# The last chunk of a convolution and gated recurrence taken as two halves

## The chip, the cores and the metric

One core of a Trainium2 chip runs the kernel. The metric is the device time in microseconds (us); times before are the median of three runs. The engines are TensorE (PE in the profile; its weight loads are PEld), VectorE (DVE), ScalarE (ACT), GpSimd (POOL) and SyncE (SP), which issues DMAs.

## The reference

2048 tokens with 128 features pass an embedding, a block with a convolution and a gated recurrence, a mixture of 8 experts, a linear state-space layer and a mixture of 16 routed and 2 shared experts. The change touches the second block alone:

```python
l1 = xn @ W1 + b1
l2 = xn @ W2 + b2
c = _conv1d(l1.T, dw_w, dw_b, (4, 4))      # 128 channels to 128, 9 taps, over positions
l1 = _conv1d(c, pw_w, pw_b, (0, 0)).T
r = sigmoid(l1 @ Wr + br)
i = sigmoid(l1 @ Wi + bi)
log_a = -8.0 * softplus(lam) * r
a = exp(log_a)
b = sqrt(1.0 - exp(2.0 * log_a)) * (i * l1)
h[t] = a[t] * h[t - 1] + b[t]              # along all positions
x1 = h * gelu(l2) + skip
```

What follows (a norm, a gated MLP, and the blocks behind it) needs x1.

## The kernel before, in words

The two convolutions are merged into one with 9 taps (w_conv). Activations of this block are held feature-major: 128 partitions are features, the free axis holds the 2048 positions in order. They are worked in four chunks of 512 positions (GC = 512, NG = 4), a PSUM bank each. Each engine runs its own instruction stream in the order written, and engines meet through semaphores. BankQueue (L70) is a list of keys known ahead that alternates two PSUM banks: fill lets TensorE wait until the entry two places before was emptied, full lets the reader wait for the entry, taken waits until it was emptied.

TensorE's loop over chunks (L1331 to L1346): nine matmuls of w_conv against the padded input lpad, shifted by one position each, add up one chunk of the convolution in the bank ("lx", c). Behind the third of these nine for chunk c, it waits until VectorE has copied chunk c - 1 out, and issues the projections of chunk c - 1 for the gates r and i, into ("r", c - 1) and ("i", c - 1). A fifth turn of the loop has only the projections of the last chunk. Between the taps of the first chunks stand small products that a later layer needs (ssm_between). All matmuls are issued in the helper mm, so their records have its line, L1238, and each fp32 matmul of this stage shows as two records. Transposes have L1245 or, behind the recurrence, L1354.

ScalarE's loop over chunks (L590 to L602), for each chunk: sigmoid of r and of i (L597), two exponentials of r (L599, L600, into ra and rb), and the square root of 1 - rb (L602), which adds the third to decay_ready. The three functions are in three tables, and a table load stands ahead of each change of function:

```python
for key, dst, b in (("r", rg, "br"), ("i", ig, "bi")):
    src = ma.full(act, (key, c))
    nc.scalar.activation(dst[:, s], src, ACT.Sigmoid, bias=column(b)).then_inc(ma.emptied, 1)
ma.taken(act, ("r", c))
nc.scalar.activation(ra[:, s], rg[:, s], ACT.Exp, scale=lamv[:, 8:9]).then_inc(decay_ready, 1)
nc.scalar.activation(rb[:, s], rg[:, s], ACT.Exp, scale=lamv[:, 9:10]).then_inc(decay_ready, 1)
act.wait_ge(decay_ready, 3 * c + 2)
nc.scalar.activation(rb[:, s], rb[:, s], ACT.Sqrt, scale=-1.0, bias=1.0).then_inc(decay_ready, 1)
```

VectorE: take_lx(c) (L902) copies chunk c of the convolution out of PSUM and adds the bias. recur(c) (L889 to L897) multiplies ig by lx as soon as i is there (L893), waits for the chunk's square root, multiplies by rb (L895), and runs the scan (L897), which starts from the last value of the chunk before. The order is written out (L905 to L918), with other work of VectorE between the chunks: take_lx(0), take_lx(1), centre_experts, recur(0), split_b2 (L876), take_lx(2), recur(1), take_lx(3), recur(2), recur(3). Behind it stand four products of the recurrence with gelu(l2) (L922), which read the positions with a stride of 16, so each needs all chunks. TensorE transposes each (L1354), VectorE adds skip (L929) and releases x1_ready; ScalarE's norms (L607) and GpSimd's additions (L457, L458) start from that, and VectorE's scaling of rows (L939) follows.

Further on the prediction names L1390 to L1404 (the shared bias rows), the shared experts (L1590), and the routed experts' turns over 79 tiles (L1607 and L1238).

Of the kernel before, what the change touches and what calls it, by code (L numbers as in the profile page):

```python
# [25 lines left out]
T = 2048  # L26
NT = T // P
GT = 4
NG = NT // GT
GC = GT * P  # L30
TAPS0 = 3
K = 9
# [11 lines left out]
SQD = float(P) ** 0.5  # L44
SCAN = ((1, 4), (4, 4), (16, 8))
POW_LEVELS = 10


COLS = ["g", "b1", "b2", "dw_b", "pw_b", "bi", "br", "lam", "bm1_0", "bm1_1", "bm1_2", "bm1_3",
# [53 lines left out]
def lm_tower_kernel(nc, ids, table, consts, cols, rows, attn_w, dw_w, wm1, wm2, moe_wg, moe_w1, moe_w2,  # L103
                    moe_beta, ssm_a, ssm_bT, ssm_c, ssm_d, ssm_wiT, ssm_woT, gate_wT, ffn_w1, ffn_w2, ffn_b1, ffn_b2,
                    consts_bf, slot_consts, rows_dram, sums_dram, out):
    with ExitStack() as ctx:
# [11 lines left out]
        w_attn = sb("w_attn", [P, 5, P])  # L118
        w_conv = sb("w_conv", [P, K, P])
        b_conv = sb("b_conv", [P, 1])  # L120
# [41 lines left out]
        lpad = sb("lpad", [P, T + 2 * HALO])  # L162
        early = sb("early", [P, 4, T])
        gl, lx, rg, ig = (early[:, n, :] for n in range(4))
# [87 lines left out]
        def xin(n):  # L252
# [10 lines left out]
        ssm_bank = [bank[2], bank[3], bank[6], bank[7]]  # L263

        G, I = range(NG), range(NT)
        tr = BankQueue(nc, ctx, "transposed", bank[0:2],
                       [("xT_a", g) for g in G] + [("xT_b", g) for g in G] + [("xT_c", g) for g in G]
                       + [("combT0", g) for g in G] + [("beta0", g) for g in G] + [("xT_d", g) for g in G] + [("uT", g) for g in G]
                       + [("xT_e", g) for g in G] + [("list",)] + [("combT1", g) for g in G])
        ma = BankQueue(nc, ctx, "for_act", bank[2:4],  # L270
                       [("l2", g) for g in G] + [(w, c) for c in G for w in ("r", "i")]
                       + [("hid0", g, e) for g in G for e in range(E0)]
                       + [("hid1", g, e, f) for g in G for e in range(SHARED) for f in range(FC)])
        def ssm_keys(lo, hi):
# [2 lines left out]
                keys += [("q", i)] + ([("pow", i)] if i < POW_LEVELS else [])  # L277
            return keys

        mv_keys = [(w, n) for n in range(3) for w in ("l1", "taps")] + [("l1", 3)] + [("lx", c) for c in G]  # L280
        mv_keys += [("wm1", g, m) for g in G for m in range(MULT)]
        mv_keys += [("local", g) for g in G] + [("scan", k) for k in range(len(SCAN))] + [("logit1", g) for g in G]
        mq = BankQueue(nc, ctx, "for_dve", bank[4:6], mv_keys)
# [216 lines left out]
        def _(act):  # L500
# [86 lines left out]
            ssm_copies(14, NT)  # L587
            extra_copies(1)
            act.wait_ge(lam_dve, 4)
            for c in G:  # L590
                if c == 1:
                    extra_copies(2)
                    extra_copies(3)
                s = slice(c * GC, (c + 1) * GC)
                for key, dst, b in (("r", rg, "br"), ("i", ig, "bi")):
                    src = ma.full(act, (key, c))
                    nc.scalar.activation(dst[:, s], src, ACT.Sigmoid, bias=column(b)).then_inc(ma.emptied, 1)  # L597
                ma.taken(act, ("r", c))
                nc.scalar.activation(ra[:, s], rg[:, s], ACT.Exp, scale=lamv[:, 8:9]).then_inc(decay_ready, 1)  # L599
# [4 lines that stand above are left out]
            for g in G:  # L604
# [6 lines left out]
                s = slice(g * GT, (g + 1) * GT)  # L611
# [4 lines left out]
            for g in G:  # L616
                for m in range(MULT):
                    n = g * MULT + m
                    src = mq.full(act, ("wm1", g, m))
# [38 lines left out]
            for i in I:  # L658
                g, j = i // GT, i % GT
                if i == 1:  # L660
                    for c in G:
                        src = tr.full(act, ("combT0", c))
# [86 lines left out]
        def _(dve):  # L749
# [138 lines left out]

            def recur(c):  # L889

                s = slice(c * GC, (c + 1) * GC)
                ma.taken(dve, ("i", c))
                link(nc.vector.tensor_tensor(ig[:, s], ig[:, s], lx[:, s], ALU.mult))  # L893
                dve.wait_ge(decay_ready, 3 * (c + 1))
                link(nc.vector.tensor_tensor(ig[:, s], ig[:, s], rb[:, s], ALU.mult))  # L895
                before = lx[:, c * GC - 1:c * GC] if c else 0.0
                link(nc.vector.tensor_tensor_scan(lx[:, s], ra[:, s], ig[:, s], before, ALU.mult, ALU.add))  # L897


            def take_lx(c):  # L900
                src = mq.full(dve, ("lx", c))
                nc.vector.tensor_scalar(lx[:, c * GC:(c + 1) * GC], src, b_conv[:], None,  # L902
                                        ALU.add).then_inc(mq.emptied, 1)

            normalise(h, skip, V_A, 0, scale=rstd, signal=False)  # L905
# [9 lines left out]
            recur(1)  # L915
            take_lx(3)
            recur(2)
            recur(3)  # L918
            prod = rg
            for g in G:  # L920
                s = slice(g * GT, (g + 1) * GT)
# [314 lines left out]
        def _(pe):  # L1236
            def mm(out_, lhsT, rhs, start=True, stop=True):
                return nc.tensor.matmul(out_, lhsT, rhs, start=start, stop=stop)  # L1238
# [89 lines left out]
            branch(0)  # L1328
            branch(1)
            mq.taken(pe, ("l1", NG - 1))  # L1330
            for c in range(NG + 1):  # L1331
                for k in range(K):
                    if c == 0 and k in (4, 8):
                        branch(k // 4 + 1)
                    if c < NG:
                        dst = mq.fill(pe, ("lx", c)) if k == 0 else dst
                        ins = mm(dst, w_conv[:, k, :], lpad[:, c * GC + k:c * GC + k + GC], k == 0, k == K - 1)
                        if k == K - 1:
                            ins.then_inc(mq.filled, 1)
                    ssm_between(c, k)  # L1340
                    if c >= 1 and k == 2:

                        mq.taken(pe, ("lx", c - 1))
                        x = lx[:, (c - 1) * GC:c * GC]
                        mm(ma.fill(pe, ("r", c - 1)), w_attn[:, 4, :], x).then_inc(ma.filled, 1)
                        mm(ma.fill(pe, ("i", c - 1)), w_attn[:, 3, :], x).then_inc(ma.filled, 1)  # L1346

            tm.taken(pe, ("ext2",))
            for g in G:
                pe.wait_ge(prod_ready, g + 1)  # L1350
                dst = tm.fill(pe, ("pT", g))
                for j in range(GT):
                    i = g * GT + j
# [351 lines left out]
```

## Time and profile before

| | us |
|---|---|
| median of 3 runs | 601.68 |
| lowest, highest | 600.45, 602.93 |
| the profiled execution's own time | 603.55 |
| its span in the profile | 601.5 |
| TensorE busy | 487.8 (81%) |
| VectorE busy | 332.1 (55%) |
| ScalarE busy | 286.4 (48%) |
| mean granted clock of TensorE | 0.883 of full |

The profile is of one execution. All stretches are in us from the start of its span, and the execution's own time is 2.05 us longer than the span. A matmul's record is the time from its start to the modelled end of its result, so neighbouring records overlap, and a merged line (xN) gives the time from the first start to the last end. The chain of waits is followed back from the last instruction to what released it each time, so it shows what set the end; the share of busy time of an engine doesn't.

### The profile page before, as it was taken

To read this page: it belongs to the slowest core of one execution; us is meant where nothing else is said; L and a number is where in the kernel's file an instruction comes from. 1 tells how busy PE (TensorE), PEld (TensorE's weight loads), DVE (VectorE), ACT (ScalarE), POOL (GpSimd) and SP (SyncE) were. 2 spreads that over 40 slices of the span, in tenths; PEclk is the share of its full clock that TensorE was granted. 3 is DMA by queue.
4 is the path that set the end of the run, shared out by engine and by line. 5 is a ranking of instruction groups with operands and counts; after the bars stand their busy time and mean duration, and the time that the engine had idled before them with its cause. 6 is when DMAs were issued, how large, how long until landed. Compare 5 with 4: busy or idle time off the path is not lost.

```text
span 601.5 us, 10365 instructions
## 1 busy us (share of the span) xinstructions
PE 487.8 (81%) x2968; PEld 374.7 (62%) x2968; DVE 332.1 (55%) x1123; ACT 286.4 (48%) x906; POOL 187.0 (31%) x192
## 2 busy tenths in 40 slices
PE   5669983389799898754998397999899999999940
PEld 4434531256646666653657164668899999999940
DVE  1751475936543697899268937101355555555516
ACT  4452676454246486651203853341355556665520
POOL 6500000600000000000300001777567777777750
PEclk9979997599779898876897887998699999999975
DMA  6550000000000000068000010222111222111128
GB/s 203 153 172 0 2 0 0 1 0 1 1 1 1 0 2 0 2 279 349 1 1 2 1 79 6 61 59 60 45 47 53 58 57 54 55 55 55 54 72 318
DMA packets 11713, 35.44 MB, mean 59 GB/s; under 512 B 4721, under 2 KB 5451, under 8 KB 11147
## 3 DMA queue, kind: packets, MB, share of 16 engines
q1 hardware_dynamic: 5451, 20.23, 9.1%
q0 software_dynamic: 6208, 14.55, 8.6%
q8 instruction: 26, 0.43, 0.3%
q14 instruction: 28, 0.23, 0.1%
HBM read 27.36 MB, written 7.41 MB: 58 GB/s over the span
## 4 chain that ended last, share of the span: by engine, by line
PE 63%; DVE 21%; ACT 9%; issue 2%; DMA 2%; SPq 1%; POOL 1%; DVEq 0%; POOLq 0%
PE pst L1238 48%; PE pst L1590 5%; DVE sb_x_row L780 3%; PE pst L1419 2%; DVE sb_bn L766 2%; ACT sb_sq L645 2%; PE pst L1473 2%; ACT sb_lpad L713 2%; DVE sb_early L1005 2%; DMA sb_late<-ys 1%; PE pst L1607 1%; ACT sb_work L635 1%; DVE sb_h L1026 1%; DVE sb_x_row L939 1%; DVE sb_late L1026 1%
## 5 line engine op out<-in xcount | busy, mean ns | idle before, releaser
L743 ACT ACTIVATE sb_sq<-pst,sb_b1T 128x128 f32<-128x128 f32 x316 | 90.5, 369 | 71.8 <-PE pst L1238 71.8
L1238 PE MATMUL pst<-sb_xT,sb_zc 128*128 128x128 f32 x632 | 86.2, 280 | 2.0 <-DVE sb_xT L1209 1.9
L1238 PE MATMUL pst<-sb_work,sb_sq 128*128 x632 | 84.5, 277 | 0.5 <-DVE sb_x_row L1213 0.5
L477 POOL DMA_INDIRECT sb_area<-rows,sb_row_list x56 | 54.5, 973 | 96.9 <-DVE sb_row_list L1175 80.2
L1238 PEld LDWEIGHTS pst<-sb_xT,sb_zc 128*128 128x128 f32 x632 | 78.7, 196 | 3.2 <-issue 2.3
L1238 PE MATMUL pst<-sb_xT,sb_w_e 128*128 128x512 f32 x128 | 69.3, 673 | 13.1 <-ACT sb_late L703 10.6
L1238 PEld LDWEIGHTS pst<-sb_work,sb_sq 128*128 128x128 f32 x632 | 77.7, 194 | 0.7 <-issue 0.7
L486 POOL DMA_INDIRECT ys<-sb_area,sb_dest_list x56 | 55.2, 985 | 23.4 <-issue 12.8
L465 POOL TENSOR_TENSOR sb_h<-sb_h,sb_row 128x512 f32<-128x512 f32 x4 | 4.9, 1267 | 170.7 <-DVE sb_x_row L780 170.7
L1207 DVE COPY sb_zc<-sb_early 128x512 f32 x79 | 36.1, 457 | 36.1 <-issue 29.3
L1238 PEld LDWEIGHTS pst<-sb_xT,sb_w_e 128*128 128x128 f32 x128 | 24.6, 214 | 42.7 <-ACT sb_late L703 21.4
L1245 PE MATMUL pst<-sb_ident,sb_x_row 128*128 128x128 f32 x96 | 22.3, 381 | 32.2 <-DVE sb_x_row L780 16.6
L645 ACT ACTIVATE sb_sq<-pst 128x128 f32<-128x128 f32 x128 | 33.6, 280 | 24.4 <-DVE sb_early L1005 24.4
L1419 PEld LDWEIGHTS pst<-sb_w_e,sb_work 128*128 128x128 f32 x256 | 37.9, 212 | 4.2 <-issue 2.6
L1245 PEld LDWEIGHTS pst<-sb_ident,sb_x_row 128*128 128x128 f32 x96 | 15.2, 194 | 38.1 <-DVE sb_x_row L780 15.4
L703 ACT ACTIVATE sb_late<-pst,sb_b1T 128x512 f32<-128x512 f32 x32 | 21.7, 686 | 34.9 <-PE pst L1238 34.4
L1419 PE MATMUL pst<-sb_w_e,sb_work 128*128 128x128 f32 x256 | 38.0, 297 | 0.0
L1213 DVE TENSOR_SCALAR sb_area<-pst,sb_area 128x128 f32<-128x128 f32 x56 | 19.7, 351 | 29.2 <-PE pst L1238 29.1
L1238 PE MATMUL pst<-sb_lpad,sb_w_conv 128*128 128x512 f32 x72 | 34.5, 610 | 0.0
L1590 PEld LDWEIGHTS pst<-sb_w_e,sb_late 128*128 128x128 f32 x256 | 30.9, 198 | 3.9 <-issue 3.9
L1005 DVE TENSOR_TENSOR sb_early<-pst,sb_row 128x512 f32<-128x512 f32 x32 | 22.0, 686 | 16.2 <-PE pst L1419 16.2
L1590 PE MATMUL pst<-sb_w_e,sb_late 128*128 128x128 f32 x256 | 30.8, 281 | 0.0
(279 smaller groups left out, 845.9 us busy)
## 6 DMA issues: line engine op xcount, KB each, us to landing
sb_work<-in_ffn_w SPq DMA_DIRECT2D x1, 4096.0 KB, 13.5
sb_early<-in_ffn_w SPq DMA_DIRECT2D x1, 4096.0 KB, 12.4
sb_late<-ys SPq DMA_DIRECT2D x4, 512.0 KB, 6.7
sb_row<-in_rows SPq DMA_DIRECT2D x1, 1216.0 KB, 7.1
rows<-sb_x_row SPq DMA_DIRECT2D x1, 1152.0 KB, 4.2
sb_w_e<-in_moe_w SPq DMA_DIRECT2D x2, 512.0 KB
sb_w_e<-in_ffn_w SPq DMA_DIRECT2D x2, 512.0 KB, 3.9
sb_xT<-ys SPq DMA_DIRECT2D x2, 512.0 KB, 7.9
```

The lines of the kernel that those rows point to most:

```text
L477: pool.indirect_dma_start(out=xin(n), out_offset=None, in_=rows_dram[0:T, :], in_offset=bass.IndirectOffsetOnAxis(ap=row_list[:, n:n + 1], ...
L486: pool.indirect_dma_start(out=ys_dram, out_offset=bass.IndirectOffsetOnAxis(ap=dest_list[:, n:n + 1], axis=0), in_=xin(n)[:, 0:P], in_offs ...
L645: ins = nc.scalar.activation(sq[:, half, q * P:(q + 1) * P], y0_of(n)[:, q * P:(q + 1) * P], ACT.Square, accum_out=ss[:, i, e:e + 1])
L703: nc.scalar.activation(hid1[:, n % 2, f, :], src, ACT.Gelu, bias=b1T[:, b:b + 1]).then_inc(ma.emptied, 1)
L743: ins = nc.scalar.activation(hT[:, n % 2, f, :], bank[4 + n % 2][:, f * P:(f + 1) * P], ACT.Gelu, bias=b1T[:, bass.ds(e * FC + f, 1)])
L1005: nc.vector.tensor_tensor(z_of(n), y0_of(n), spread_row(ROW_GAMMA + 4 * (n % 2), 4), ALU.mult).then_inc(y0_scaled, 1)
L1207: nc.vector.tensor_copy(w1_in[:, n % 2, :], w_e1_all[:, bass.ds(expert[n] * FH, FH)])
L1213: nc.vector.tensor_scalar(xin(n)[:, 0:P], bank[6 + n % 2][:, 0:P], xin(n)[:, bass.ds(expert[n] + R_COMB, 1)], None, ALU.mult).then_inc(ry_ ...
L1238: return nc.tensor.matmul(out_, lhsT, rhs, start=start, stop=stop)
L1245: ins = nc.tensor.transpose(dst[:, j * P:(j + 1) * P], xn[:, g * GT + j, :], ident[:])
L1419: ins = nc.tensor.matmul(dst[:, q * P:(q + 1) * P], hid0[:, (i // GT) % 2, e, (i % GT) * P:(i % GT + 1) * P], w_e2[:, e, :], start=False, ...
L1590: ins = nc.tensor.matmul(dst[:, j * P:(j + 1) * P], hid1[:, n % 2, f, j * P:(j + 1) * P], w_sh2[:, e, f * P:(f + 1) * P], start=(e == 0 an ...
```

## The change

The constant CHUNKS lists five chunks: three of 512 positions, and the last 512 as two of 256. ScalarE, VectorE and TensorE loop over these instead of over four groups. The bank queues for_act and for_dve get the keys of a fifth chunk. VectorE's order gets take_lx(4) between recur(2) and recur(3), and recur(4) at the end.

```diff
--- before.py
+++ after.py
@@ -44,6 +44,9 @@
 SQD = float(P) ** 0.5
 SCAN = ((1, 4), (4, 4), (16, 8))
 POW_LEVELS = 10
+
+
+CHUNKS = ((0, GC), (GC, 2 * GC), (2 * GC, 3 * GC), (3 * GC, 3 * GC + GC // 2), (3 * GC + GC // 2, T))
 
 
 COLS = ["g", "b1", "b2", "dw_b", "pw_b", "bi", "br", "lam", "bm1_0", "bm1_1", "bm1_2", "bm1_3",
@@ -263,12 +266,13 @@
         ssm_bank = [bank[2], bank[3], bank[6], bank[7]]
 
         G, I = range(NG), range(NT)
+        C = range(len(CHUNKS))
         tr = BankQueue(nc, ctx, "transposed", bank[0:2],
                        [("xT_a", g) for g in G] + [("xT_b", g) for g in G] + [("xT_c", g) for g in G]
                        + [("combT0", g) for g in G] + [("beta0", g) for g in G] + [("xT_d", g) for g in G] + [("uT", g) for g in G]
                        + [("xT_e", g) for g in G] + [("list",)] + [("combT1", g) for g in G])
         ma = BankQueue(nc, ctx, "for_act", bank[2:4],
-                       [("l2", g) for g in G] + [(w, c) for c in G for w in ("r", "i")]
+                       [("l2", g) for g in G] + [(w, c) for c in C for w in ("r", "i")]
                        + [("hid0", g, e) for g in G for e in range(E0)]
                        + [("hid1", g, e, f) for g in G for e in range(SHARED) for f in range(FC)])
         def ssm_keys(lo, hi):
@@ -277,7 +281,7 @@
                 keys += [("q", i)] + ([("pow", i)] if i < POW_LEVELS else [])
             return keys
 
-        mv_keys = [(w, n) for n in range(3) for w in ("l1", "taps")] + [("l1", 3)] + [("lx", c) for c in G]
+        mv_keys = [(w, n) for n in range(3) for w in ("l1", "taps")] + [("l1", 3)] + [("lx", c) for c in C]
         mv_keys += [("wm1", g, m) for g in G for m in range(MULT)]
         mv_keys += [("local", g) for g in G] + [("scan", k) for k in range(len(SCAN))] + [("logit1", g) for g in G]
         mq = BankQueue(nc, ctx, "for_dve", bank[4:6], mv_keys)
@@ -587,13 +591,13 @@
             ssm_copies(14, NT)
             extra_copies(1)
             act.wait_ge(lam_dve, 4)
-            for c in G:
+            for c in C:
                 if c == 1:
                     extra_copies(2)
                     extra_copies(3)
-                s = slice(c * GC, (c + 1) * GC)
+                s = slice(*CHUNKS[c])
                 for key, dst, b in (("r", rg, "br"), ("i", ig, "bi")):
-                    src = ma.full(act, (key, c))
+                    src = ma.full(act, (key, c))[:, 0:s.stop - s.start]
                     nc.scalar.activation(dst[:, s], src, ACT.Sigmoid, bias=column(b)).then_inc(ma.emptied, 1)
                 ma.taken(act, ("r", c))
                 nc.scalar.activation(ra[:, s], rg[:, s], ACT.Exp, scale=lamv[:, 8:9]).then_inc(decay_ready, 1)
@@ -888,18 +892,19 @@
 
             def recur(c):
 
-                s = slice(c * GC, (c + 1) * GC)
+                s = slice(*CHUNKS[c])
                 ma.taken(dve, ("i", c))
                 link(nc.vector.tensor_tensor(ig[:, s], ig[:, s], lx[:, s], ALU.mult))
                 dve.wait_ge(decay_ready, 3 * (c + 1))
                 link(nc.vector.tensor_tensor(ig[:, s], ig[:, s], rb[:, s], ALU.mult))
-                before = lx[:, c * GC - 1:c * GC] if c else 0.0
+                before = lx[:, s.start - 1:s.start] if c else 0.0
                 link(nc.vector.tensor_tensor_scan(lx[:, s], ra[:, s], ig[:, s], before, ALU.mult, ALU.add))
 
 
             def take_lx(c):
                 src = mq.full(dve, ("lx", c))
-                nc.vector.tensor_scalar(lx[:, c * GC:(c + 1) * GC], src, b_conv[:], None,
+                lo, hi = CHUNKS[c]
+                nc.vector.tensor_scalar(lx[:, lo:hi], src[:, 0:hi - lo], b_conv[:], None,
                                         ALU.add).then_inc(mq.emptied, 1)
 
             normalise(h, skip, V_A, 0, scale=rstd, signal=False)
@@ -915,7 +920,9 @@
             recur(1)
             take_lx(3)
             recur(2)
+            take_lx(4)
             recur(3)
+            recur(4)
             prod = rg
             for g in G:
                 s = slice(g * GT, (g + 1) * GT)
@@ -1328,22 +1335,24 @@
             branch(0)
             branch(1)
             mq.taken(pe, ("l1", NG - 1))
-            for c in range(NG + 1):
+            for c in range(len(CHUNKS) + 1):
+                lo, hi = CHUNKS[c] if c < len(CHUNKS) else (T, T)
                 for k in range(K):
                     if c == 0 and k in (4, 8):
                         branch(k // 4 + 1)
-                    if c < NG:
-                        dst = mq.fill(pe, ("lx", c)) if k == 0 else dst
-                        ins = mm(dst, w_conv[:, k, :], lpad[:, c * GC + k:c * GC + k + GC], k == 0, k == K - 1)
+                    if c < len(CHUNKS):
+                        dst = mq.fill(pe, ("lx", c))[:, 0:hi - lo] if k == 0 else dst
+                        ins = mm(dst, w_conv[:, k, :], lpad[:, lo + k:hi + k], k == 0, k == K - 1)
                         if k == K - 1:
                             ins.then_inc(mq.filled, 1)
                     ssm_between(c, k)
                     if c >= 1 and k == 2:
 
                         mq.taken(pe, ("lx", c - 1))
-                        x = lx[:, (c - 1) * GC:c * GC]
-                        mm(ma.fill(pe, ("r", c - 1)), w_attn[:, 4, :], x).then_inc(ma.filled, 1)
-                        mm(ma.fill(pe, ("i", c - 1)), w_attn[:, 3, :], x).then_inc(ma.filled, 1)
+                        at, end = CHUNKS[c - 1]
+                        x = lx[:, at:end]
+                        mm(ma.fill(pe, ("r", c - 1))[:, 0:end - at], w_attn[:, 4, :], x).then_inc(ma.filled, 1)
+                        mm(ma.fill(pe, ("i", c - 1))[:, 0:end - at], w_attn[:, 3, :], x).then_inc(ma.filled, 1)
 
             tm.taken(pe, ("ext2",))
             for g in G:
```

## Rows read from the trace of the kernel before

**Rows 1.** the page, part 1: busy us (share of the span), xinstructions
```profile
PE 487.8 (81%) x2968; PEld 374.7 (62%) x2968; DVE 332.1 (55%) x1123; ACT 286.4 (48%) x906; POOL 187.0 (31%) x192
```
**Rows 2.** chain of waits, 84 to 128 us: start us, us, what
```profile
85.06 7.15 PE pst L1238 x16
...
92.31 0.76 DVE sb_early L902
...
95.84 1.28 ACT L599
...
97.14 0.72 ACT sb_late L599
...
99.78 0.64 ACT sb_late L602
...
100.51 0.70 DVE sb_early L895
...
101.24 1.30 DVE sb_early L897
...
102.56 3.81 DVE sb_early L922 x4
```
**Rows 3.** timeline of ScalarE: start us, us, what [idle before <- releaser]
```profile
64.51 1.26 ACT L597 ACTIVATE sb_early<-pst,sb_col 128x512 f32<-128x512 f32 x2
...
69.73 0.63 ACT L602 ACTIVATE sb_late<-sb_late 128x512 f32<-128x512 f32 x1
...
91.73 0.63 ACT L602 ACTIVATE sb_late<-sb_late 128x512 f32<-128x512 f32 x1
92.38 1.28 ACT L597 ACT_TABLE_LOAD   x1
94.28 0.69 ACT L597 ACTIVATE sb_early<-pst,sb_col 128x512 f32<-128x512 f32 x1 [0.62 <-PE pst L1238]
95.14 0.69 ACT L597 ACTIVATE sb_early<-pst,sb_col 128x512 f32<-128x512 f32 x1 [0.17 <-PE pst L1238]
```
**Rows 4.** timeline of TensorE, last convolution and shared expert
```profile
86.88 5.32 PE L1238 MATMUL pst<-sb_lpad,sb_w_conv 128*128 128x512 f32 x12
...
405.27 7.31 PE L1590 MATMUL pst<-sb_w_e,sb_late 128*128 128x128 f32 x64
```
**Rows 5.** groups by form: xcount | busy us, mean ns | idle before
```profile
L743 ACT ACTIVATE sb_sq<-pst,sb_b1T 128x128 f32<-128x128 f32 x316 | 90.5, 369 | 71.8 <-PE pst L1238 71.8
...
L703 ACT ACTIVATE sb_late<-pst,sb_b1T 128x512 f32<-128x512 f32 x32 | 21.7, 686 | 34.9 <-PE pst L1238 34.4
...
L897 DVE TENSOR_TENSOR_SCAN sb_early<-sb_late,sb_early 128x512 f32<-128x512 f32 x4 | 5.1, 1270 | 0.1
...
L893 DVE TENSOR_TENSOR sb_early<-sb_early 128x512 f32<-128x512 f32 x4 | 2.7, 686 | 0.4 <-ACT sb_early L597 0.2
...
L882 DVE TENSOR_TENSOR sb_xT<-sb_row,sb_area 128x1024 f32<-128x1024 f32 x1 | 1.2, 1204 | 0.0
```
**Rows 6.** stretches: us, busy of each engine, PEclk (1.00 is 2.4 GHz)
```profile
99.00:100.00 1.00, 0.00 (x0) 0.00 (x0) 0.00 (x0) 0.99 (x2) 0.00 (x0) 0.55 0.00 0
122.00:123.00 1.00, 1.00 (x3) 0.47 (x2) 0.00 (x0) 0.94 (x2) 0.00 (x0) 0.50 0.00 0
123.00:124.00 1.00, 1.00 (x3) 0.19 (x1) 0.00 (x0) 1.00 (x1) 0.00 (x0) 1.00 0.00 0
416.00:418.00 2.00, 2.00 (x14) 2.00 (x13) 0.69 (x1) 0.00 (x0) 1.52 (x2) 0.63 0.29 69
```
**Rows 7.** the chain of waits from 404 to 440 us
```profile
415.43 6.22 PE pst L1238 x32
...
426.44 3.41 PE pst L1238 x16
...
432.08 1.79 PE pst L1238 x16
```

## The prediction

> **What bounds the kernel now.** I read the page first, for the share of each engine: TensorE is busy 81% of the span and ScalarE only 48%, so on average a change that gives ScalarE more to do looks free [rows 1]. The average is of no use here, since the change touches one stage of 40 us. So I read next the chain that ended last, in that stage [rows 2]. Up to 92.2 us it runs over TensorE's convolution of the last chunk, then VectorE's copy out of it, the two gate projections, and from 95.14 us on over ScalarE: sigmoids, a table load, two exponentials, a table load, the square root. From there it goes to VectorE: a multiplication and the scan, and then the four products of L922, which read all positions strided and so can't begin before the last scan is done (102.56 us). Everything behind is released by those products. An end of the last scan that comes later by some amount moves what follows by as much.
>
> Then I read ScalarE's own order of time, to see how near it is to binding before 95 us [rows 3]. The square root of the chunk before ends at 92.36, the load of the sigmoid table fills 92.38 to 93.66, and the last chunk's first sigmoid starts at 94.28. It waited 0.62 us for its projection, and the second waited 0.17 more. So ScalarE is within 0.8 us of being the bound of the last chunk already. For each chunk it loads three tables of 1.28 us, sigmoid, exponential and square root, whatever the chunk's size: with nothing to wait for, a chunk takes 5.85 us (64.51 to 70.36) and 1.30 us for the load ahead of it.
>
> **The change, part by part.** TensorE: nine more convolution matmuls and two more projections, with half the columns in all that belong to the last 512 positions. Each matmul is two records here. A record of 512 columns takes 5.32 / 12 = 0.44 us [rows 4], one of 128 columns in the late shared expert 7.31 / 64 = 0.11 us [rows 4], a quarter, so there is no floor in between, and I take 0.22 us for 256. The convolution's sum stays the same. Walked through from 85.06, where the projections of chunk 2 are released in both kernels [rows 2]: these end at 86.9, chunk 3 (its first half) is convolved at 86.9 + 12 x 0.22 = 89.5, VectorE copies it out by about 90.1 (0.76 less 0.26, and the handover), three steps of chunk 4 run meanwhile to 90.9, and both projections of chunk 3 end at 91.8. That is ahead of 93.68, when ScalarE can take them: 1.9 us of cover. If the halves cost TensorE the full 0.44 us, the projections of chunk 3 would end near 96.7 and add some 3 us; that is the upper end, and the 128-column row speaks against it.
>
> VectorE: one more copy out, one more set of two multiplications and a scan. The copy of chunk 4 is queued behind the recurrence of chunk 2, whose second multiplication waits for the square root that ends at 92.36. That recurrence is then done at 92.46 + 0.72 + 1.29 = 94.5, the convolution of chunk 4 at 91.8 + 12 x 0.22 = 94.4, the copy at 95.0, and the projections of chunk 4 at 96.0. TensorE, and behind it ScalarE, wait for that copy; ScalarE asks for it at 99.79, so it is covered by 3.8 us. Without that cover it would cost what the recurrence takes. The recurrence of chunk 3 (two multiplications, a scan) lies between 95 and 100 us, where VectorE idles.
>
> ScalarE: this is the term that counts. An activation with half the columns doesn't take half the time. Gelu, which like the sigmoid reads PSUM and adds a bias column, takes 686 ns for 512 columns and 369 for 128 [rows 5]: 0.83 ns a column, so 256 columns less save 0.21 us. Five activations (two sigmoids, two exponentials, a root) save 1.06, and a half chunk takes 5.85 - 1.06 = 4.79 us. From 92.38: load to 93.68, chunk 3 to 98.47, load to 99.79, chunk 4 to 104.58. Before, the last root ended at 99.78 + 0.63 = 100.41. So ScalarE ends **4.17 us later**: three more loads at 1.28 to 1.30 are 3.9, the fixed part of five more activations about 1.0, less the 0.8 it no longer waits.
>
> What the first half gives back on VectorE: behind the last root there are a multiplication and a scan of 256 positions. Multiplications of 1024 and 512 columns take 1.204 and 0.686 us [rows 5], 1.01 ns a column: 0.26 less. A scan of 256 is not in the trace. Priced like the multiplication it saves 0.26, at exactly half of its 1.28 it saves 0.64. It has the multiplication's fixed part, 0.17, most likely, which gives 0.56; I take that. The sum is 4.17 - 0.26 - 0.56 = 3.35, or **+3.3 us**. The bounds: with no fixed part at all in an activation (0.63 / 512 a column) the ten halves would give back 1.0 more, +2.3; with the scan's lower saving it is +3.6.
>
> The row of the load [rows 2] bears on one rule. The load begins 0.02 us behind the activation ahead of it, and the next activation starts 0.01 us behind it: a switch costs 1.30 us. The Trainium skill (ScalarE: Activation LUTs, What ACT_TABLE_LOAD costs) adds a drain of about 1380 ns to each, 2.66 us in all. By that rule three more switches would be 8.0 us instead of 3.9 and the kernel 7.4 us slower; this trace disagrees, since no such gap stands between the load and its neighbours.
>
> Nothing else is moved. The bank queue for VectorE holds one entry more, so later entries change banks, but always two alternate. No DMA is added or moved, and neither SP's nor POOL's queue meets this stage; POOL's additions start from x1_ready and shift along with their release.
>
> TensorE's clock: before, it was at its full level, 2.4 GHz, to about 99 us, then at 1.2 GHz until 123 us [rows 6], so the transposes behind the last scan already run at the low level. With 3 us more of idle ahead of them they run at the same level; I cost that at nothing.
>
> **The sum against the times.** The profiled execution has a span of 601.5 and a time of its own of 603.55 (2.05 around the span), 1.87 above the median of 601.68. With +3.3 the span is 604.8 and that execution's time 606.9; against the median it is **605.0**. No change can be told from one within 0.5%, 3.0 us, and the three times shown lie 2.5 us apart, so the forecast lies just beyond that line.
>
> **Rivals.**
> First, the shift of all that follows moves a return or a fall of TensorE's clock, and the new place is kinder. The place: within 416 to 418 us the clock falls to 1.2 GHz [rows 6] while TensorE is on the chain [rows 7], with 6.22 us for 32 records from 415.43 and 3.41 us from 426.44 for what takes 1.79 from 432.08 on. Without that fall the second piece would save 1.6 us, and of the 6.22 us some 4.6 lie behind 417 and would save 2.3: 3.9 together against +3.3, **601.1**, not slower. It decides once more than 0.3 us of the added time is taken back that way, because then the change is under 0.5%. For it: such work was done at 2.4 GHz elsewhere, and the times shown scatter. Against it: everything ahead of that stretch shifts alike, so nothing says that it should vanish.
> Second, TensorE's halves are dearer than the columns say, or the clock returns later behind the added idle; the work it carries at 1.2 GHz around 121 us costs twice as much: up to 3 us more, **608.0**. The 128-column row speaks against the first, and the second would be some tenths.
> Third, a table switch costs the load and as much again. In this kernel each of the three added loads would then hold up ScalarE for 2.6 instead of 1.3 us, 3.9 more in all: **608.9**. Rows 2 and 3 speak against it. That is the drain rule of the Trainium skill, in the page named above.
> Fourth, the activations' fixed part is smaller than I read from the gelu rows: +2.3 to +3.0, **604.0 to 604.7**, which is the same case at another price.
>
> **How the numbers follow.** The lengthened ScalarE chain has 0.80: 0.50 with more than 3.0 us added and 0.30 with less (the fourth). The kinder clock has 0.12, of which 0.04 where it takes back so much that the kernel is faster by over 0.5%, and 0.08 within. Dearer halves have 0.06 and the dearer switch 0.02. So faster is 0.04, within 0.5% 0.30 + 0.08 = 0.38, slower 0.58. The range takes the bounds of the chain (604.0 to 605.3), half the effect of the clock below and above, and half of the second rival: 602.6 to 607.4. Outside are a full win of the clock, the end of the second rival and the third, under 0.2 together.
>
> **What would show it.** In the profile after: 15 table loads instead of 12 among the gates; ScalarE without a wait of more than 0.1 us from 86.2 us, but for the second sigmoid of chunk 2, up to a last root ending near 104.6; activations of 256 columns at 0.42 to 0.51 us; the projections of chunk 3 ready near 91.8 and of chunk 4 near 96.0; the last scan of some 0.73 us ending at 105.9 and the products of L922 starting there; an equal chain from there on. The forecast is wrong if a load is missing from the second half, if ScalarE waits for chunk 4's projections, or if the time between the products and the end isn't what it was.

## The result and the profile after

The changed kernel took 609.01 us (median, 607.68 to 609.86), the kernel before beside it 601.66 (600.45 to 602.93): a ratio of 1.0118, 95% interval 1.0099 to 1.0136. That is slower, as forecast, but by 7.35 us where 3.3 were forecast, and outside the range of 602.6 to 607.4. Two later comparisons of the same two kernels (below) gave 1.0098 and 1.0084, so about 6 us is the better figure of the size; the scatter is part of the story. The ratio of a comparison is not the quotient of its two medians and can differ from it by some tenths of a per cent; where that matters, both are given.

The page of the kernel after, engines in busy us (share of the span); it answers to [rows 1]. The span is 608.0 us, 6.5 more:

```profile
PE 493.9 (81%) x2990; PEld 382.7 (63%) x2990; DVE 331.8 (55%) x1127; ACT 290.8 (48%) x914; POOL 187.2 (31%) x192
```

TensorE got 22 records, 11 matmuls, and is busy 6.1 us more, though it has no more columns to do. That is the first hint: it did some of the same work at half speed. The chain of waits of the kernel after, from 84 to 130 us (start, us, what), answers to [rows 2]:

```profile
84.72 3.45 PE pst L1245 x4
...
88.19 0.69 ACT sb_early L601
...
88.90 1.28 ACT L603
...
92.84 0.63 ACT sb_late L606
...
93.49 1.28 ACT L601
...
99.58 1.28 ACT L601
...
105.25 0.42 ACT sb_late L606
...
105.76 0.44 DVE sb_early L899
...
106.23 0.76 DVE sb_early L901
...
107.01 3.82 DVE sb_early L929 x4
```

From 88.19 us the chain lies on ScalarE without a break, eight table loads deep, up to the last root: that ScalarE binds is what the prediction expected. What it did not expect is the first line: the four records of chunk 2's projections, which took 1.98 us before, take 3.45. TensorE's timeline shows what came ahead of them (engine, line, shape, [idle before it <- releaser]), here of the kernel before:

```profile
75.40 7.89 PE L1238 MATMUL pst<-sb_lpad,sb_w_conv 128*128 128x512 f32 x18
85.06 1.98 PE L1238 MATMUL pst<-sb_early,sb_w_attn 128*128 128x512 f32 x4 [1.78 <-DVE sb_early L902]
```

and of the kernel after, which answers to [rows 4]:

```profile
75.05 6.61 PE L1245 MATMUL pst<-sb_lpad,sb_w_conv 128*128 128x512 f32 x18
84.72 3.43 PE L1245 MATMUL pst<-sb_early,sb_w_attn 128*128 128x512 f32 x4 [3.06 <-DVE sb_early L907]
87.95 4.34 PE L1245 MATMUL pst<-sb_lpad,sb_w_conv 128*128 128x256 f32 x18
92.13 1.03 PE L1245 MATMUL pst<-sb_early,sb_w_attn 128*128 128x256 f32 x4
```

and the stretches (us, TensorE's busy us, granted clock, 1.00 being 2.4 GHz, DMA share, GB/s) when its clock fell, which answer to [rows 6]:

```profile
82.00:84.00 2.00, 0.00 (x0) 1.00 0.00 0
84.00:86.00 2.00, 1.28 (x2) 0.78 0.00 0
86.00:88.00 2.00, 2.00 (x4) 0.50 0.00 0
88.00:90.00 2.00, 2.00 (x10) 0.87 0.00 0
...
122.00:123.00 1.00, 0.18 (x2) 0.50 0.00 0
...
128.00:129.00 1.00, 1.00 (x3) 0.50 0.00 0
129.00:130.00 1.00, 0.74 (x2) 0.76 0.00 0
```

Three taps of chunk 3 stand ahead of chunk 2's projections. At 256 columns they are done in half the time, but VectorE's copy of chunk 2 (L907), queued behind the last step of split_b2 (L890), comes no sooner:

```profile
83.20 0.69 DVE L890 CAST sb_area<-sb_xT 1x1024 bf16<-1x1024 f32 x1
83.92 0.75 DVE L907 TENSOR_SCALAR sb_early<-pst,sb_b_conv 128x512 f32<-128x512 f32 x1
```

So the same written order leaves TensorE 3.06 us without work instead of 1.78, and its clock goes to 1.2 GHz just after the projections begin.

ScalarE's rows after answer to [rows 3, 5]: its timeline, then the groups by form (busy us, mean ns), of 60 to 107 us.

```profile
86.49 0.69 ACT L601 ACTIVATE sb_early<-pst,sb_col 128x512 f32<-128x512 f32 x1 [4.66 <-PE pst L1245]
88.19 0.69 ACT L601 ACTIVATE sb_early<-pst,sb_col 128x512 f32<-128x512 f32 x1 [1.02 <-PE pst L1245]
...
94.78 0.84 ACT L601 ACTIVATE sb_early<-pst,sb_col 128x256 f32<-128x256 f32 x2
...
99.15 0.42 ACT L606 ACTIVATE sb_late<-sb_late 128x256 f32<-128x256 f32 x1
```

```profile
L601 ACT ACT_TABLE_LOAD x5 | 6.4, 1283 | 1.8 <-PE pst L1245 1.7
...
L601 ACT ACTIVATE sb_early<-pst,sb_col 128x256 f32<-128x256 f32 x4 | 1.7, 470 | 0.0
...
L606 ACT ACTIVATE sb_late<-sb_late 128x256 f32<-128x256 f32 x2 | 0.8, 416 | 0.0
```

The 15 loads are there, 256 columns take 470 and 416 ns, and a half chunk with its load takes 6.09 us (93.49 to 99.58), as predicted. What stretched the chain is the waits for chunk 2's projections: 4.66 us ahead of the first sigmoid (4.05 before) and 1.02 us ahead of the second (0.17 before), 1.46 more in all.

**Where the time went.** All profiles reach the work at 36 us within half a us of each other, and around there TensorE's clock falls and returns at a different moment in each (in one it doesn't fall). So I measure the stage by its length, from the start of centre_experts on VectorE to the start of the four products. Rows of VectorE's timeline, kernel before and kernel after:

```profile
69.54 1.21 DVE L864 TENSOR_REDUCE sb_wmean<-sb_w_e 128x8 f32<-128x1024 f32 x1
```

```profile
69.19 1.21 DVE L868 TENSOR_REDUCE sb_wmean<-sb_w_e 128x8 f32<-128x1024 f32 x1
```

Before it is 102.56 - 69.54 = 33.02 us, after it is 107.01 - 69.19 = 37.82: **4.80 us longer**, of which 3.35 were forecast. Behind the start of the products follow 498.94 us before and 500.99 after, 2.05 more. Ahead of it the profile after is 0.35 shorter. The sum is the 6.5 of the spans. So there are two questions: the 1.45 us in the stage, and the 2.05 behind it, where nothing was changed.

The second has most of its answer in the chain of waits around 200 us. Rows of the kernel before, of the kernel after, and of a kernel without any halves (split_b2 later, below), all for the same matmuls:

```profile
191.70 4.92 PE pst L1238 x32
...
201.00 2.03 PE pst L1238 x4
```

```profile
196.40 5.98 PE pst L1245 x32
...
206.76 2.39 PE pst L1245 x4
```

```profile
189.53 6.00 PE pst L1241 x32
```

From the start of the 32 records to the end of the four are 11.33 us before and 12.75 after, 1.42 of the 2.05: TensorE's granted clock was 0.50 over all of 198 to 208 us in the kernel after, and 0.66 over 194 to 204 in the kernel before. This stretch takes 12.75 us in five of the thirteen profiles and 11.31 to 11.36 in the other eight; two of the five are of kernels without halves, and both repeats of the changed kernel are among the eight. So this part comes from where the clock stood and not from the change. Over all profiles the stretch behind the products, with equal instructions, took 497.32 to 500.99 us.

The late fall of the clock [rows 7] was not avoided; it came again at the same work:

```profile
421.96 6.25 PE pst L1245 x32
...
433.01 3.41 PE pst L1245 x16
...
438.62 1.79 PE pst L1245 x16
```

### The profile page after: what moved, and what is told of

Same layout as the page of the kernel before. It is cut to its first block, busy times and chain, and to the rows that moved or that the text cites. A ratio compares the mean times of both kernels' runs of the same rounds, so it can differ in the third digit from the quotient of the medians.

```text
span 608.0 us, 10424 instructions
## 1 busy us (share of the span) xinstructions
PE 493.9 (81%) x2990; PEld 382.7 (63%) x2990; DVE 331.8 (55%) x1127; ACT 290.8 (48%) x914; POOL 187.2 (31%) x192
## 4 chain that ended last, share of the span: by engine, by line
PE 63%; DVE 20%; ACT 11%; DMA 2%; issue 2%; SPq 1%; DVEq 0%; POOL 0%; POOLq 0%
PE pst L1245 48%; PE pst L1599 5%; DVE sb_x_row L784 2%; PE pst L1428 2%; DVE sb_bn L770 2%; ACT sb_sq L649 2%; DMA sb_skip<-ys 2%; PE pst L1482 2%; DVE sb_early L1012 2%; ACT sb_lpad L717 2%; PE pst L1616 1%; ACT sb_work L639 1%; DVE sb_h L1033 1%; PE pst L1252 1%; DVE sb_x_row L946 1%
## 5 line engine op out<-in xcount | busy, mean ns | idle before, releaser
L1245 PE MATMUL pst<-sb_lpad,sb_w_conv 128*128 128x512 f32 (+1 forms) x90 | 35.0, 525 | 0.0
L461 POOL TENSOR_TENSOR sb_h<-sb_h,sb_skip 128x512 f32<-128x512 f32 x4 | 5.1, 1263 | 85.8 <-DVEq L939 85.8
```

## The experiments

All ratios are against the kernel before on the same chip.

**Six half taps ahead of the projections.** The changed kernel, with TensorE's work ahead of the wait as long as it was.

```diff
-                    if c >= 1 and k == 2:
+                    if c >= 1 and k == (5 if c == 3 else 2):
```

> The changed kernel, with the projections of chunk 2 issued behind six instead of three half-size taps of chunk 3, so that TensorE waits for VectorE's copy with as much convolution work behind it as before the change. Theory: the fall of the clock to 1.2 GHz at about 85 us comes from the 3.06 us without work (1.78 before), so with the six taps the four records of the projections take 1.98 us again instead of 3.43, and the products of L929 start 1.2 to 1.5 us earlier than the 107.0 of the changed kernel; the whole takes 607.0 to 608.0. Rival: the clock falls there for another reason (a phase that has nothing to do with the pause), the projections stay at 3.4 us and the time at 609.

605.44 us, ratio 1.0059 (1.0038 to 1.0080); 607.0 to 608.0 had been expected. TensorE's timeline and VectorE's products of this kernel:

```profile
84.56 1.98 PE L1245 MATMUL pst<-sb_early,sb_w_attn 128*128 128x512 f32 x4 [1.78 <-DVE sb_early L907]
```

```profile
105.40 3.84 DVE L929 TENSOR_TENSOR sb_early<-sb_early 128x512 f32<-128x512 f32 x4
```

The pause is 1.78 us, the records take 1.98, and the stage takes 105.40 - 69.01 = 36.39 us: 3.37 more than before, against 3.35 forecast. Without the fall the prediction's sum holds, and so does its time (605.0 against 605.44). The stage is 1.43 shorter than in the changed kernel, as expected; the whole gained more than expected, 3.5 us against the first comparison and 2.3 against the second.

**A longer pause without halves.** The kernel before, with chunk 2's projections behind the first tap of chunk 3.

```diff
-                    if c >= 1 and k == 2:
+                    if c >= 1 and k == (0 if c == 3 else 2):
```

> The kernel before with one number changed: the projections of chunk 2 stand behind the first tap of chunk 3 instead of the third. No halves, the same instructions. TensorE then pauses some 3.5 us for VectorE's copy instead of 1.8. Work moved behind the projections costs two taps, 1.75 us. Theory: the clock falls in that pause as in the changed kernel, the four records of the projections take 3.4 to 3.7 us instead of 1.98, and the products start 3.1 to 3.6 later: 604.8 to 605.5. Rival: the fall in the changed kernel has to do with the smaller matmuls; then the records stay at 1.98 and the whole takes 603.4.

604.71 us, ratio 1.0030 (1.0014 to 1.0047). TensorE's timeline:

```profile
84.45 3.50 PE L1238 MATMUL pst<-sb_early,sb_w_attn 128*128 128x512 f32 x4 [3.51 <-DVE sb_early L902]
```

The same 512-column records take 3.50 us, with no small matmul near them. So the pause is enough, and the halves matter to the clock only through it. The stage took 36.27 us, 3.25 more (105.18 - 68.91), as computed: 1.5 for the fall and 1.75 for the two taps that now stand behind the projections. In all profiles taken, these projections took 3.43 to 3.78 us behind a pause of 3.06 to 3.51 us (five profiles) and 1.88 to 1.98 behind one of 1.79 or none (eight).

**The gates alone.** The kernel before with ScalarE's and VectorE's work on the last 512 positions in halves, and TensorE untouched.

```diff
-            for c in G:
+            for c, (lo, hi) in enumerate(CHUNKS):
...
-                    src = ma.full(act, (key, c))
+                    src = ma.full(act, (key, group))[:, lo - group * GC:hi - group * GC]
...
+            recur(4)
```

> The kernel before, with only ScalarE's gates and VectorE's recurrence of the last 512 positions in two halves; TensorE's matmuls, the copies out and their order are those of before. Theory: TensorE's clock doesn't fall at 85 us, and ScalarE's three added loads and five added activations move the last root from 100.4 to 105.6 (the two halves start from the second projection at 95.14), less 0.8 on VectorE, so the products start near 107.0. If a delay of the products costs its own length alone, the whole takes 601.7 + 4.4 = 606.1. If it also moves TensorE's later returns to 2.4 GHz, as the 2 us that the changed kernel loses behind the products suggest, 607.5 to 608.5.

607.38 us, ratio 1.0092 (1.0061 to 1.0122). The stage took 103.68 - 66.20 = 37.48 us, 4.46 more, of which 4.4 were expected. So the halves on ScalarE and VectorE alone, with no halved matmul and no early fall, cost the stage more than the full change does without its fall (3.37), since here the halves start from projections of full width. The times scatter from 604.28 to 609.86 and fit both a plain delay (606.1) and more; this run did not decide the second question.

**One set of loads for both halves.** The changed kernel; ScalarE does the four sigmoids, then two exponentials and one root over 512.

```diff
...
+            gates(NG - 1)
+            gates(NG)
+            ma.taken(act, ("r", NG))
+            decays(slice(3 * GC, T))
+            roots(slice(3 * GC, T), 3 * NG - 1)
...
```

> The changed kernel, with ScalarE taking the last two chunks together, function by function (four sigmoids of 256, then two exponentials and one root of 512), so that it loads 12 tables for the gates instead of 15; TensorE and VectorE's recurrence stay halved. Theory: the loads are the main term. ScalarE now waits for the last projection (ends near 97.5 at the latest), its last root ends near 102.5 instead of 105.7 and the products start near 103.9 instead of 107.0, 3.1 us earlier; the whole takes 604 to 606. Rival: the halved matmuls and copies carry most of the added time; then it stays above 607.

604.41 us, ratio 1.0034 (1.0012 to 1.0056). VectorE's timeline:

```profile
102.82 0.42 DVE L913 TENSOR_TENSOR sb_early<-sb_early,sb_late 128x256 f32<-128x256 f32 x1 [6.05 <-ACT sb_late L606]
103.28 0.75 DVE L915 TENSOR_TENSOR_SCAN sb_early<-sb_late,sb_early 128x256 f32<-128x256 f32 x1
104.06 0.42 DVE L911 TENSOR_TENSOR sb_early<-sb_early 128x256 f32<-128x256 f32 x1
104.52 0.42 DVE L913 TENSOR_TENSOR sb_early<-sb_early,sb_late 128x256 f32<-128x256 f32 x1
104.98 0.75 DVE L915 TENSOR_TENSOR_SCAN sb_early<-sb_late,sb_early 128x256 f32<-128x256 f32 x1
105.77 3.82 DVE L943 TENSOR_TENSOR sb_early<-sb_early 128x512 f32<-128x512 f32 x4
```

The last root ends at 102.71 where it ended at 105.67, 3.0 us earlier with the same 3.06 us pause and the same fall. The loads are the main term. But my 3.1 for the products missed: with one root for both halves, both recurrences queue behind it, 2.95 us from 102.82 on instead of 1.25, and the stage is only 1.32 shorter (36.50). The time fell by more than that, by 3 to 5 us against the three comparisons of the changed kernel, which the stage doesn't explain.

**A plain delay, 5.0 and 2.5 us.** The kernel before, with four or two unread multiplications on VectorE ahead of the products.

```diff
             prod = rg
+            for _ in range(4):
+                link(nc.vector.tensor_tensor(zc[:].rearrange("p n c -> p (n c)"), lx[:, 0:2 * GC], ra[:, 0:2 * GC],
+                                             ALU.mult))
```

> The kernel before, with four multiplications of 128x1024 (about 1.24 us each with the step between, 4.9 to 5.0 in all) on VectorE between the last scan and the products; nothing else differs, and their result is never read. It measures what a delay at this place costs. Theory: more than its length, since TensorE comes out of a longer pause and its clock returns later with respect to its work: 601.7 + 5.0 + 1.5 to 2.5 = 608.2 to 609.2, with the losses on TensorE's matmuls at 1.2 GHz. Rival: the delay shifts all behind it alike and costs 5.0: 606.7, and the 2 us behind the products in the changed kernel have another cause.

> The kernel before with two added multiplications of 128x1024 on VectorE ahead of the products, 2.5 us of pure delay. Theory: a delay costs its own length, within the scatter of where the clock stands: 601.9 + 2.5 = 604.4. Rival: what follows the products gets dearer with the delay, by some tenths of each us: over 605.0.

606.81 us, ratio 1.0073 (1.0046 to 1.0100), and 603.89, ratio 1.0023 (1.0005 to 1.0041). Times 602, that is 4.4 us for a stage 5.04 longer and 1.4 for one 2.54 longer; by the medians it is 5.1 and 1.4. My theory for the first, 1.5 to 2.5 us of extra cost behind the products, fell. A delay at this place costs its length or a little less.

**The changed kernel again, and an equal delay without the fall.** The changed kernel was run twice more, the second time beside the kernel with six half taps and one unread multiplication of 1.24 us.

> The changed kernel as it is, once more, beside more runs of the kernel before. The delay run showed that a plain delay of 5.0 us ahead of the products costs 5.1 and no more, so the part of the changed kernel's time that lies behind the products (2 us in its profile) is in doubt. Theory: the chain up to the products is 4.8 us later (3.35 for the gates, 1.4 for the clock's fall at 85 us) and the rest is where the clock happened to stand in those executions: then this run gives 606.0 to 607.5. Rival: something in the changed kernel costs 2 us more behind the products in every execution: 608.5 to 609.5 again.

> The changed kernel as it is, beside the two above on the same chip. Theory (chain 4.8 to 5.2 us longer, the rest alike): 607.0 to 607.5, at most 0.8 above the run with six taps and a delay. Rival (the fall costs more behind the products): 608.3, 1.5 or more above that run.

> The changed kernel with six half taps ahead of chunk 2's projections (no fall of the clock at 85 us) and one added multiplication of 1.24 us ahead of the products, so that these start 4.6 us later than in the kernel before, nearly as late as in the changed kernel (4.8 to 5.2). Theory: the fall costs what it delays the products by, and no more, so that this kernel comes near the changed one: 606.5 to 607.0. Rival: an early fall of the clock costs another 1 to 2 us behind the products; then the changed kernel beside it stays 1.5 us or more above this one.

The changed kernel took 607.94 us, ratio 1.0098 (1.0078 to 1.0117), and 607.81, ratio 1.0084 (1.0053 to 1.0114), both a few tenths above what was expected. The six taps with a delay took 608.95, ratio 1.0091 (1.0058 to 1.0124), where 606.5 to 607.0 were expected: no less than the changed kernel beside it, though its clock doesn't fall at 85 us. So the rival that an early fall costs something more behind the products has no support. The stages of the two repeats took 38.19 and 38.17 us, 5.15 more than before, a little more than in the first profile, since the projections took 3.78 us there.

**The cause of the pause moved away.** VectorE's order changed: split_b2 in two parts behind recur(1) and recur(2), so that chunk 2 is copied out as soon as it is there. Once on the kernel before, once on the changed one.

```diff
...
             recur(0)
-            split_b2()
             take_lx(2)
             recur(1)
+            split_b2(0)
             take_lx(3)
             recur(2)
+            split_b2(1)
             recur(3)
...
```

> The kernel before with VectorE's order changed: the copy of chunk 2 and recur(1) stand ahead of split_b2, whose two parts fill VectorE's later waits. Theory: TensorE has no pause at 83 to 85 us any more, the convolution of chunk 3 ends 1.9 us earlier (90.3), its projections too, ScalarE waits for them, and the products start 2.0 us earlier: 599.7. If ScalarE's chain were the bound of this stage in the kernel before, it would gain the whole 3.4 us that the copy moves: 598.3. If what was gained is lost at the clock, 601.7.

> The changed kernel with the same order of VectorE as in the run with split_b2 moved. TensorE has no pause, so no fall of the clock is due, and what is left of the change is its gates. Theory: ScalarE's root of chunk 2 ends near 90.4, two half chunks of 6.1 us follow, the products start near 104.0, 3.4 us behind the kernel with 512 and the same order; the whole takes 603.1 when that one takes 599.7. Rival: the halves cost more than ScalarE's chain also without the pause; then it is over 605.

601.60 us, ratio 0.9975 (0.9953 to 0.9997), and 601.82, ratio 1.0005 (0.9991 to 1.0020). On the kernel before, the stage is 30.98 us, 2.04 shorter, as computed, but the whole is not: 599.7 was expected, and 601.60 is 0.3 us below the median of the kernel before (601.91). In the profile the stretch behind the products is 1.43 us longer (500.37), with the 6.00 us shown above in it, so most of what the stage gained was lost again there, the last of the outcomes named ahead. On the changed kernel, where TensorE's timeline shows

```profile
79.94 1.88 PE L1248 MATMUL pst<-sb_early,sb_w_attn 128*128 128x512 f32 x4
81.65 4.05 PE L1248 MATMUL pst<-sb_lpad,sb_w_conv 128*128 128x256 f32 x18
```

without a pause or a fall, it is 100.67 - 67.63 = 33.04 us, some 5 us shorter than in the changed kernel and 2.06 more than the 512 version in the same order. I had expected 3.4 for that difference: here ScalarE starts chunk 2 1.3 us earlier with halves, because three half taps stand ahead of chunk 2's projections and TensorE, not the copy, sets their start. The expected 603.1 missed too. The order without halves has the only ratio below 1, by a quarter of a per cent, and it hangs on two of its twelve executions, 596.7 and 596.9, which are 3 us below its others and which I can't explain; by the medians both kernels are within 0.3 us of the kernel before. That moving split_b2 makes the kernel faster is not shown; that the changed kernel with it is level with the kernel before is.

**All together.** The stage's added length from one profile each, what the ratio gives times 602 us, and the difference of the medians:

```
kernel                            stage   added   whole   medians
changed, first comparison         37.82   +4.8    +7.1    +7.4
changed, second                   38.19   +5.2    +5.9    +6.0
changed, third                    38.17   +5.2    +5.1    +5.4
six half taps                     36.39   +3.4    +3.6    +3.7
gates alone                       37.48   +4.5    +5.5    +5.7
loads once                        36.50   +3.5    +2.0    +2.7
longer pause, no halves           36.27   +3.3    +1.8    +2.8
delay 5.0                         38.06   +5.0    +4.4    +5.1
delay 2.5                         35.56   +2.5    +1.4    +1.4
six half taps and delay           37.65   +4.6    +5.5    +6.5
split_b2 later                    30.98   -2.0    -1.5    -0.3
halves and split_b2 later         33.04    0.0    +0.3    -0.1
```

By the ratios the whole follows the stage to within some 1.5 us either way, with no side preferred, but for the first comparison of the changed kernel, 2.3 above; by the medians three rows lie 1.7 to 2.6 above.

## Why the prediction was wrong

- **That ScalarE's chain is the bound, and that a half chunk takes far more than half the time: right.** A half chunk with its load was put at 6.09 us and took 6.09; the multiplication and the scan behind the last root were put at 0.42 and 0.73 and took 0.43 and 0.75. With the clock's fall removed, the stage grew by 3.37 us (3.35 forecast).
- **The step that failed** is the walk of TensorE from 85.06, "where the projections of chunk 2 are released in both kernels" and "these end at 86.9". The release is the same, the end isn't. I looked at what the halves bring later in the walk and not at what they take away ahead of it: TensorE's three taps as cover for VectorE's copy. They end near 81.7 us instead of 83.3, the pause grows to 3.06 us, the clock falls, and the projections take 3.43 us instead of 1.98 and end near 88.2. ScalarE is the bound from there on, so the 1.45 us (3.43 against 1.98; 1.80 in the repeats, whose projections took 3.78) go into the sum in full. The prediction's 4.17 of ScalarE becomes 5.6 to 6.0.
- **The clock was looked for in the wrong place.** The text asked what the fall from about 99 us does, and the pause ahead of it, and named a late stretch for a rival; the pause at 83 us was in the trace with 1.78 us, and was in no rival. The first rival, that a late fall would vanish, did not come: it stood again at the same matmuls.
- **The ends of the range** are not quite the sums of the terms named for them: 604.0 less half of the clock's 3.9 us is 602.05 (602.6 stated), and 605.3 with as much on top is 607.25 (607.4 stated). The measured medians of 607.8 to 609.0 lie outside either way.
- **Halves that are dearer for TensorE: no.** A 256-column record was put at 0.22 us, and 12 of them took 2.75, 0.23 each. A dearer table switch: no; from the end of the root at 93.47 to the first sigmoid of chunk 3 at 94.78 are 1.31 us, load included. The drain of 1380 ns of the Trainium skill (ScalarE: Activation LUTs, What ACT_TABLE_LOAD costs) is not seen: behind 14 of the 15 loads the next activation starts within 0.3 us, and behind the other it waits for TensorE.
- **"Everything behind moves by as much":** right as far as the scatter lets one see. The delays showed 4.4 and 1.4 us (5.1 and 1.4 by the medians) for 5.0 and 2.5. The 2 us behind the products in the first profile shrank to 0.4 and 0.3 in the profiles of the repeats (499.38 and 499.20 us behind the products' start, 498.94 before), and 1.4 of them are the clock around 200 us. Whether a part of the last us of the changed kernel's 6 is its own stays open; the scatter of one comparison is as large.

## What to carry to other kernels

Cutting a piece in two on an engine that changes tables for each piece doubles the tables, not only the fixed costs: three loads of 1.28 us each here, on the chain. And where a written order puts n steps ahead of a wait as cover, halving the steps halves the cover: count the pause in us, not in steps, and look at what TensorE's clock does in a pause of the new length. Put the copy that others wait for ahead of work that nobody waits for, before changing sizes.

## What the runs showed of the hardware

- Ahead of chunk 2's projections, a pause of TensorE of 1.8 us left its clock at 2.4 GHz in every profile that has it, one of 3.06 or 3.07 us came with 1.2 GHz in all four, and one of 3.51 in its one. In two of the four the clock fell within the pause (near 82.3 us) and stayed low to about 89.3; in the first profile it fell just behind the pause and stayed low to about 88.5, with TensorE busy from 84.72 on. The length of a pause is no safe bound by itself: in the kernel before a pause of 2.06 us ends at 227.84 us, with another of 0.95 us four us ahead of it, and from 229 us the granted clock is 0.50. The Trainium skill (TensorE: Matmul & The Clock Gate, Part 1) puts the gate's state down to how busy the array has been recently; the runs agree.
- Equal instructions came to centre_experts at 66.20 to 69.54 us. In the profile that was earliest, the gates alone, the clock was 1.00 over 36 to 46 us; it was 0.66 there in the kernel before (second row):

```profile
36.00:46.00 10.00, 8.63 (x27) 4.20 (x28) 3.27 (x17) 4.86 (x9) 0.00 (x0) 1.00 0.15 48
```

```profile
36.00:46.00 10.00, 8.35 (x15) 3.73 (x16) 3.55 (x18) 4.46 (x5) 0.00 (x0) 0.66 0.20 66
```

  So up to 3 us between two executions can come from the clock in one early stage. For one and the same kernel, the changed one, the start was 69.19 us with a clock of 0.66 there and 67.73 and 67.93 with 0.83. That section of the Trainium skill (TensorE: Matmul & The Clock Gate) says that the number of slow matmuls varies from run to run of one kernel; this agrees. A change of half a per cent needs executions by the dozen here: the kernel before alone lay between 599.89 and 604.12 us.
